# Carrying a strip from one layer into the next, and gathering two rows ahead of a block's end

## What was changed

Three things are done. The second strip buffer becomes one tensor that lives through both layers: layer 0 no longer turns its last strip after its loop, and layer 1 no longer zeroes that buffer, but turns it, as it stands, in its first group; the spare slot in `bases` between the layers goes. The row and index buffers of layer 1 and of `last_rows` become one pair, and GpSimd gathers the first `EARLY = 2` rows of `last_rows` after the loop of layer 1, while the last strip is turned. Two buffers of `last_rows` lie in the carried strip's memory.

```diff
+EARLY = 2
-                dve.tensor_copy(bases[0:1, 1:G0 + 1], starts[:, 0:G0])
-                link(dve.tensor_copy(bases[0:1, G0 + 2:], starts[:, G0:]))
+                link(dve.tensor_copy(bases[0:1, 1:], starts))
...
-            sept0, slot0 = ((0, 0), (G0 * SPG, G0 + 1))[l]
+            sept0, slot0 = ((0, 0), (G0 * SPG, G0))[l]
-                strip = [sb(f"strip{l}{k}", [P, NT, STRIP], F32, s8) for k in range(2)]
+                strip = [sb(f"strip{l}", [P, NT, STRIP], F32, s8), carried_strip]
+                idx, rows = row_mem[0] if l == 1 else (sb(f"fidx{l}", [P, RB, JT], I32, s8), sb(f"frows{l}", [P, RB, JT, F], F32, s8))
...
+                    if l == 1:                                
+                        for q in range(EARLY):
+                            take(pool, s_idx[q])
+                            take(pool, s_rows_free[q])
+                            for k in range(JT):
+                                pool.indirect_dma_start(rows[:, q, k, :], None, tab_l[l].ap(),
+                                                        bass.IndirectOffsetOnAxis(ap=idx[:, q, k:k + 1], axis=0)).then_inc(last_got[q], 16)
...
-                    zero(strip[1][:, :, :], NT).then_inc(s_full[1], 1)
+                    if l == 0:
+                        zero(strip[1][:, :, :], NT).then_inc(s_full[1], 1)
+                    else:
+                        act.sem_inc(s_full[1], 1)
...
-                    for u in range(4):
-                        pieces(1, u)
+                    if l == 1:
+                        for u in range(4):
+                            pieces(1, u)
...
                 def _(pool):
-                    for q in range(RB):
+                    for q in range(EARLY, RB):
                         pool.sem_inc(s_rows_free[q], 1)
-                    with pool.Fori(0, n_rows // RB):
+                    for q in range(EARLY, RB):
+                        gather(q)
+                    with pool.Fori(0, n_rows // RB - 1):
                         for q in range(RB):
+                            gather(q)
```

More of the change, by code:

```diff
@@ L124, in build @@
         firsts = sb("firsts", [1, 2 * ROWS], I32)
-        bases = sb("bases", [1, GROUPS + 2], I32)
+        bases = sb("bases", [1, GROUPS + 1], I32)
         seam = sb("seam", [P, NT])
@@ L814, in fast_path @@
                 AHEAD = KB - 1
-                strip = [sb(f"strip{l}{k}", [P, NT, STRIP], F32, s8) for k in range(2)]
+                strip = [sb(f"strip{l}", [P, NT, STRIP], F32, s8), carried_strip]
                 turned = [sb(f"turned{l}{k}", [P, 4 * P], F32, s8) for k in range(2)]
-                idx = sb(f"fidx{l}", [P, RB, JT], I32, s8)
-                rows = sb(f"frows{l}", [P, RB, JT, F], F32, s8)
+                idx, rows = row_mem[0] if l == 1 else (sb(f"fidx{l}", [P, RB, JT], I32, s8), sb(f"frows{l}", [P, RB, JT, F], F32, s8))
                 hot = sb(f"hot{l}", [P, 2, JT, WIN], F32, s8)
@@ L912, in _ @@
                             store(i * (sept_it // SPG) + (j + slot0), 1 - j % 2)
-                    store(LOOPS * (sept_it // SPG) + slot0, 1)
+                    if l == 1:
+                        store(LOOPS * (sept_it // SPG) + slot0, 1)
                 @block.tensor
@@ L943, in _ @@
                         sum_row(rows_it - 1)
-                    for u in range(4):
-                        for piece in PER[u]:
-                            turn(1, piece)
+                    if l == 1:
+                        for u in range(4):
+                            for piece in PER[u]:
+                                turn(1, piece)
                 @block.vector
@@ L1151, in last_rows @@
                 pos = sb("pos", [P, 2, 2, BW], F32, s4)
-                idx = sb("lidx", [P, RB, JT], I32, s4)
-                rows = sb("lrows", [P, RB, JT, F], F32, s4)
+                idx, rows = row_mem[0]
                 hot = sb("lhot", [P, 2, JT, WIN], F32, s4)
@@ L1162, in last_rows @@
                 centre_g = sb("centre_g", [P, F], F32, s4)
-                adj_x = sb("adj_x", [P, 2, BW], F32, s4)
-                con_x = sb("con_x", [P, 2, BW], F32, s4)
+                spare_s = carried_strip.ap().rearrange("p h w -> p (h w)")
+                adj_x, con_x = (spare_s[:, n * 2 * BW:(n + 1) * 2 * BW].rearrange("p (g n) -> p g n", g=2) for n in range(2))
                 spare_e = edge.ap()[:, A_LO:A_KEY + 1, :].rearrange("p a e -> p (a e)")
@@ L1184, in last_rows @@
                 s_idx, s_rows_free = ([ls(f"{n}{q}") for q in range(RB)] for n in ("idx", "rows_free"))
-                s_got = [sem(f"l_got{q}", True) for q in range(RB)]
+                s_got = last_got
                 s_hot, s_wm, s_agg, s_add, s_iota = (ls(n) for n in ("hot", "wm", "agg", "add", "iota"))
@@ L1246, in _, with gather @@
                 def _(pool):
-                    for q in range(RB):
+                    def gather(q):
+                        take(pool, s_idx[q])
+                        take(pool, s_rows_free[q])
+                        for k in range(JT):
+                            pool.indirect_dma_start(rows[:, q, k, :], None, tab_l[1].ap(),
+                                                    bass.IndirectOffsetOnAxis(ap=idx[:, q, k:k + 1], axis=0)).then_inc(s_got[q], 16)
+                    for q in range(EARLY, RB):
                         pool.sem_inc(s_rows_free[q], 1)
-                    with pool.Fori(0, n_rows // RB):
+                    for q in range(EARLY, RB):
+                        gather(q)
+                    with pool.Fori(0, n_rows // RB - 1):
                         for q in range(RB):
[L1251 to L1255, removed]
+                            gather(q)
                     for u in on_pool:
@@ L1413, in unit_kept @@
                         act.activation(unit_t[:, at:at + n * P], ps_h[:, 0:n * P], ACT.Copy).then_inc(s_uk, 1)
-                    for r in range(RB):
+                    for r in range(EARLY, RB):
                         indices(r)
@@ L1759, in _ @@
                   link(dve.tensor_copy(flags[0:1, 1:2], flags[0:1, 0:1]))
+        strip_stack = ctx.enter_context(ExitStack())
+        carried_strip = sb("carried_strip", [P, NT, STRIP], F32, strip_stack)
+        row_mem = []
+        last_got = [sem(f"l_got{q}", True) for q in range(RB)]
         table_phase(0)
@@ L1769, in build @@
         with nc.If(flag(0) == 0):
+            row_stack = ctx.enter_context(ExitStack())
+            row_mem.append((sb("row_idx", [P, RB, JT], I32, row_stack), sb("row_buf", [P, RB, JT, F], F32, row_stack)))
             fast_path(1)
-            offs_stack.close()
             last_rows()
+            row_stack.close()
         with nc.Else():
```

## The program it belongs to

```python
# L0: two convolutions, per edge a typed linear map, an attention weight and a sum over dst
h   = typed_linear(feat[src], W, etype)                 # W: [5, 64, 64]
att = sigmoid(leaky_relu(h_l + h_r)) * edge_weight
agg = segment_sum(msg, dst, num_segments=6250)          # conv 0: 8 heads, elu; conv 1: 1 head, + feat @ Wres + bres
x   = layernorm(x + L0(x))
# L1: row = src, col = dst
Wh   = x @ W + b
sim  = dot(Wh[row], Wh[col]) / max(|Wh[row]| * |Wh[col]|, 1e-8)
base = adj_v * softplus(deg_coeff[0] * deg_v + deg_coeff[1]) * (row != col)
prop_pos = segment_sum((base * relu(sim))[:, None] * Wh[col], row)
prop_neg = segment_sum((base * -relu(-sim))[:, None] * Wh[col], row)
x    = layernorm(x + softplus(scale) * (c[0] * prop_pos + c[1] * prop_neg + c[2] * Wh))
```

## The kernel as it stood

| what | value |
|---|---|
| median of three runs | 4496.03 us |
| profiled execution, its span | 4490.9 us, 4489.3 us |
| busy: TensorE, VectorE, ScalarE, GpSimd | 69%, 69%, 34%, 69% |
| gathers in `fast_path` (L857) | 2352, 2255.2 us busy, 828.6 us idle before them |
| gathers in `last_rows` (L1254) | 784, 744.7 us busy, 282.0 us idle before them |
| turning a strip on TensorE (L922) | 2842 transposes, 478.0 us |
| stores of strips (L908) | 696, 256 KB in most |

### Its profile

One profiled execution on the slowest core, in us unless ns is written; L12 is line 12 of the kernel. 1 busy time (PEld: TensorE's weight loads), 2 busy tenths in 40 slices (PEclk: granted clock), 3 DMA queues, 4 the chain that ended last, 5 costly groups with the idle time before them and its releaser, 6 DMA issues. The chain is left out here.

```text
span 4489.3 us, 63104 instructions
## 1 busy us (share of the span) xinstructions
PE 3097.6 (69%) x15756; PEld 1866.3 (42%) x15756; DVE 3078.7 (69%) x5467; ACT 1521.8 (34%) x3196; POOL 3096.3 (69%) x3192
## 2 busy tenths in 40 slices
PE   4677777777777777777655556565557777768788
PEld 3344454454544445444434444344332223222233
DVE  6776776777767777777555555555548887768877
ACT  3432232332322322232432212122135555545543
POOL 0477777777777777777167777777757777777734
PEclk7898888888888888888777778777769999989999
DMA  2333332333333333333322222222235665546655
GB/s 56 125 101 88 94 102 86 96 96 90 100 92 90 103 95 87 94 100 91 101 85 75 73 65 79 69 74 71 67 108 165 167 167 163 158 124 171 168 138 154
DMA packets 321036, 474.49 MB, mean 106 GB/s; under 512 B 77804, under 2 KB 111853, under 8 KB 320670
## 3 DMA queue, kind: packets, MB, share of 16 engines
q1 hardware_dynamic: 217422, 366.95, 24.7%
q0 software_dynamic: 100352, 102.96, 12.2%
q10 hardware_dynamic: 2896, 0.59, 0.1%
HBM read 266.31 MB, written 203.92 MB: 105 GB/s over the span
## 5 line engine op out<-in xcount | busy, mean ns | idle before, releaser
L857 POOL DMA_INDIRECT frows<-messages,fidx x2352 | 2255.2, 959 | 828.6 <-issue 669.3
L938 PE MATMUL fps_b<-hot_key,hot_lo 128*128 128x343 f32 x3136 | 1260.2, 509 | 431.1 <-PEq L67 420.6
L999 DVE TENSOR_TENSOR strip<-strip,fps_b 128x343 f32 x1568 | 787.9, 502 | 551.2 <-DVEq L67 537.6
L872 ACT ACTIVATE turned<-fps_t 128x512 f32<-128x512 f32 (+1 forms) x754 | 431.8, 573 | 1776.5 <-ACTq L67 1774.5
L1254 POOL DMA_INDIRECT lrows<-messages,lidx x784 | 744.7, 950 | 282.0 <-issue 223.1
L928 PE MATMUL fps_sum<-hot,frows 128*64 128x80 f32 x4704 | 545.3, 299 | 538.1 <-PEq L67 538.1
L938 PEld LDWEIGHTS fps_b<-hot_key,hot_lo 128*128 128x128 f32 x3136 | 548.9, 209 | 762.4 <-issue 712.8
L928 PEld LDWEIGHTS fps_sum<-hot,frows 128*64 128x64 f32 x4704 | 516.4, 193 | 631.4 <-issue 631.4
L967 DVE TENSOR_SCALAR hot_key<-iota_f,edge 128x343 f32<-128x343 f32 x1574 | 757.8, 482 | 0.0
L922 PE MATMUL fps_t<-ident,strip 128*128 128x128 f32 x2842 | 478.0, 293 | 48.4 <-PEq L67 48.3
L1434 ACT ACTIVATE pos<-l_c,coeff 128x1024 f32<-128x1024 f32 (+2 forms) x325 | 340.4, 1047 | 476.8 <-PE l_c L1299 475.7
(11 more groups left out here) (214 smaller groups left out, 1779.4 us busy)
## 6 DMA issues: line engine op xcount, KB each, us to landing
adj<-turned SPq DMA_DIRECT2D x696, 256.0 KB
edge<-adj SPq DMA_DIRECT2D x199, 512.0 KB
frows<-messages,fidx POOLq DMA_INDIRECT x2352, 2.4
adj_x<-adj SPq DMA_DIRECT2D x65, 512.0 KB
messages<-msg SPq DMA_DIRECT2D x14, 1120.0 KB, 4.6
lrows<-messages,lidx POOLq DMA_INDIRECT x784
edge<-adj SPq DMA_DIRECT2D x18, 384.0 KB
edge<-adj SPq DMA_DIRECT2D x26, 256.0 KB
```

What stands on the lines that cost most here:

```text
L857: pool.indirect_dma_start(rows[:, q, k, :], None, tab_l[l].ap(), bass.IndirectOffsetOnAxis(ap=idx[:, q, k:k + 1], axis=0)).then_inc(s_got[ ...
L872: act.activation(turned[j][:, 0:(b - a) * P], ps_t[j][:, 0:(b - a) * P], ACT.Copy).then_inc(s_t_free, 1)
L938: pe.matmul(ps_b[n % KB][:, 0:NT * TWIN], hot_lo[:, s % 2, k, :], hot_key[:, n % KB, :], start=True, stop=True).then_inc(s_b, 1)
L999: dve.tensor_tensor(part, part, ps_b[n % KB][:, 0:NT * TWIN].rearrange("p (h w) -> p h w", w=TWIN), ALU.add).then_inc(v, 1)
```

## Forecast, written ahead of the run

Layer 0's tail was taken to hold up everything, and VectorE, TensorE and ScalarE to pace the last block before 3807 us. 4496.0 - 23.4 + 4.2 = 4476.8 us; predicted 4476.5, range 4462 to 4485.

## Timing with the edit

About level: a run takes 0.41% less time than it did.

The changed kernel takes 4472.87 us (median of five runs, 4472.38 to 4480.36) against 4496.03 us before (five runs, 4486.39 to 4499.93). The ratio over these runs is 0.9959, with a 95% interval from 0.9945 to 0.9973: 12 to 25 us less. The profiled executions, 4490.9 us before and 4480.4 us after, lie at different ends of their kernels' spread, so the two traces are compared stretch by stretch and not by their ends.

The account below looks back on a forecast made before the run.

Parts of the forecast that it names:

- The gain at layer 0's end: Between layer 0's last row sum and layer 1's table: removing the last strip's turn and store gains 23.4 us, all on the path.
- The lead of two rows: In the last block: GpSimd's lead of some 31 us runs into four buffers, worth nothing; ScalarE's 45.1 us of waits remain.
- The late start: At layer 1's end: 28 early gathers keep GpSimd until 3286.8, so the next block starts about 4 us later.
- The sum: Whole kernel: 4496.0 us less 23.4 at layer 0's end plus 4.2 for the late start gives 4476.8 us.
- The two ways in which it might have come out otherwise: Last block: lead lasts, 31 us more gone (about 4446), one chance in ten; layer 1's end: 24 us tail more than doubles, about 4500.

## Review

### Why the prediction was right, and the term that was off

**The gain at layer 0's end was right.** The prediction said that turning and storing layer 0's last strip holds up everything for the 26 us between the last row sum and layer 1's table, that layer 1's first group already turned an empty strip and can turn this one for nothing, and that 23.4 us go. VectorE's gap there fell from 26.38 to 1.86 us, so 24.5 us went, and layer 1 took as long as before (1064.45 us against 1063.63). This is the main cause of the outcome: with the early gathers kept and this tail put back, the kernel took 4502.28 us, 0.18% more than the kernel before (4491.61 us in the runs beside it; interval 0.05% to 0.30%), and with the strip carried and no row gathered early it took 4472.01 us, 0.42% less (interval 0.28% to 0.57%). The whole change stands at 4472.87 us.

**The lead of two rows was worth nothing, as forecast, and for the reason given.** Gathers issued back to back look like a bottleneck: GpSimd issued one every 1.25 us through most of the block. But in the last block's first 515 us no row was waited for, so the other engines set the pace, and GpSimd was held at four full buffers, by 4.30 and 3.63 us before the change. With two rows' head start it was held for 47.7 us in five waits, and after the last of them it stood where it would have stood: the same gather started 259.7 us into the block, and 257.2 us before the change. ScalarE's waits for rows, which all come later, stayed: 46.5 us against 45.1. With none, one, two and three rows gathered early the last block took 1207.2, 1206.9, 1207.0 and 1203.1 us; as it took 1203.2 us with two rows and layer 0's tail put back, these 4 us are no sure gain of the third row. With eight row buffers in the last block in place of four, which can hold the lead, two rows gathered early made ScalarE's waits for rows vanish, and the block took 1178.9 us, against 1194.2 with eight buffers and no row early. The Trainium skill, Perfetto Trace Analysis, section Optimization Strategy, says that consistent bubbles on an engine that should be saturated can mean that there isn't enough SBUF or PSUM for its next tile, the number of buffers among the reasons; these traces agree as to GpSimd's bubbles, with 47.7 us of long waits at four buffers and none at eight.

**The late start was mis-sized.** The prediction took the last block to start 4 us later, because GpSimd issues 28 gathers while the strip is stored and meets the others at the block's end. The direction held, but it cost 8.3 us (25.83 to 34.10 us after the last row sum). The gathers ended as forecast, 27.6 us after the last row sum against the 28.0 in the prediction's numbers. The step that failed is the time to leave the block after GpSimd's last gather: the prediction's numbers leave 2.1 us for it (3284.67 + 4.2 - 3286.8), and it was 6.55 us (gather ended at 3263.91, next load at 3270.46). With three rows gathered early it was 7.70 us, with two rows and layer 0's tail put back 6.55 us again.

**The sum.** By the traces it is 24.5 less 8.3, so 16.2 us gained; the prediction had 23.4 less 4.2, so 19.2. The ratio gives 18.4 us, with 12 to 25 as its interval, and the medians differ by 23.2 us. The runs can't tell 16 from 19 us. The forecast time, 4476.5 us (the prediction's own sum gave 4476.8), is 3.6 us from the median; that it came so close is in part luck, as five runs of the kernel before alone lay 13.5 us apart.

The two ways in which it might have come out otherwise didn't occur: the lead did not last, and layer 1's strip tail was not doubled by the gathers beside it (its last piece was copied 23.8 us after the last row sum with two rows gathered beside it, 22.8 us before the change).

### What to carry to other kernels

Where two phases each begin with a dummy step and end with a drain, hand the last real piece to the next phase's dummy step: here the drain of 24.5 us went, and the next phase took 1064.5 us where it had taken 1063.6. Starting an engine earlier is worth something only if its buffers can hold the lead until the stretch where others wait for it; look for that engine's own waits for buffers ahead of that stretch first. Work put beside a drain has to end before it, with the engine's way out counted: one early row cost no late start, two cost 8 us, three 27. Of the kernels tried, the two early rows paid only together with eight buffers (4446.05 us); with four, the carried strip alone did as well (4472.01 us).

### What the runs showed of the hardware

A block whose last work was GpSimd's indirect DMAs was left late: in four kernels where the early gathers ended last, 6.55 us (three times) and 7.70 us passed from the end of GpSimd's last gather's record to the next block's first load, where 1.6 us of idling sufficed after a VectorE instruction at layer 0's end. The record of a gather is 0.94 us long, while the page gives 2.4 us from issue to landing. The Trainium skill, Perfetto Trace Analysis, section DMA Instruction — SWDGE (GPSIMD), says that such a record ends when the descriptors are written and not when the data has moved; the two numbers here agree with that. The landing explains about 1.5 of the 6.55 us at most: after the change the last gather ended at 3263.91, its last packets moved by 3265.2, and from there to the next block's load at 3270.46 the DMA engines moved nothing and no engine shows an instruction. What GpSimd does in that rest isn't in the trace, and stays open.

With eight row buffers and two rows gathered early, 46.5 us of ScalarE's waits for rows vanished and the last block became only 28.1 us shorter. The other 18.4 us reappear almost whole as waits of ScalarE for other engines: for TensorE's products of node pairs (`l_c`) they rose from 475.2 to 485.0 us, and for VectorE's moments in the layer norm from 19.6 to 27.7 us. That those engines' work had been hidden behind the waits for rows is read from these totals; no run tried it.
